# Twelve of 64 comparison blocks of each mixture stage made on GpSimd between its scatters, in a ring of eight

### What does this kernel compute?

```python
capacity = int(math.ceil(T / E * CAPACITY_FACTOR))       # T = 2048 tokens, E = 8: 320
top1_idx = jnp.argmax(probs, axis=-1)
top1_prob = jnp.max(probs, axis=-1)
order = jnp.lexsort((-top1_prob, top1_idx))
sorted_e = top1_idx[order]
start = jnp.cumsum(counts) - counts
pos_in_group = jnp.arange(T) - start[sorted_e]
keep_sorted = pos_in_group < capacity
final_e = jnp.where(keep, top1_idx, 0)                   # dropped tokens go to expert 0
```

### What does the change do?

GpSimd makes the blocks of twelve steps, all plain comparisons, in each mixture stage: three before the first scatter, and then three among the four scatters of each group. VectorE makes the other 52. A new semaphore, `s_bp`, counts GpSimd's blocks, and TensorE waits for it or for VectorE's `s_bf` by step. Both writers wait until TensorE has read the block that was in the ring's place; the ring has eight places, not six.

```diff
-RANK_RING = 6
+RANK_RING = 8
+POOL_STEPS = (6, 10, 14, 17, 26, 30, 33, 39, 46, 49, 55, 58)
+        s_bp = sem("s_bp")
+        def steps_of_pool(f, n):
+            return len(POOL_STEPS) * f + sum(m <= n for m in POOL_STEPS)
+        def steps_of_dve(f, n):
+            return STEPS * f + n + 1 - steps_of_pool(f, n)
...
                 pool.wait_ge(s_zero, 64)
-                for i in range(TILES):
+                def compare(n):
+                    g, j = n // TILES, n % TILES
+                    pool.wait_ge(s_pwc, 4 * f + g + 1)
+                    past(pool, s_rk, STEPS * f + max(0, n - RANK_RING + 1))
+                    pool.tensor_scalar(before[:, n % RANK_RING, :], prow[:, g * HALF:(g + 1) * HALF], r8[:, 2, j:j + 1], None,
+                                       ALU.is_lt if g < j // 4 else ALU.is_le).then_inc(s_bp, 1)
+                def scatter(i):
                     if i % 4 == 0:
                         pool.wait_ge(s_slot, 4 * f + i // 4 + 1)
                     pool.indirect_dma_start(sorted_dram[f][:, :], bass.IndirectOffsetOnAxis(ap=slot[:, i:i + 1], axis=0),
                                             xn[:, i, :], None).then_inc(s_scat, 16)
+                pool.wait_ge(s_dg, 4 * (f + 1))
+                for g in range(4):
+                    first, second, third = POOL_STEPS[3 * g:3 * g + 3]
+                    compare(first)
+                    for c in range(4):
+                        if g > 0:
+                            scatter(4 * (g - 1) + c)
+                        if c == 1:
+                            compare(second)
+                        if c == 2:
+                            compare(third)
+                for i in range(TILES - 4, TILES):
+                    scatter(i)
...
-                    past(dve, s_rk, STEPS * f + max(0, n - RANK_RING + 1))
...
-                    ins.then_inc(s_bf, 1)
+                    if n not in POOL_STEPS:
+                        past(dve, s_rk, STEPS * f + max(0, n - RANK_RING + 1))
...
+                        ins.then_inc(s_bf, 1)
...
-                    pe.wait_ge(s_bf, STEPS * f + n + 1)
+                    if n in POOL_STEPS:
+                        pe.wait_ge(s_bp, steps_of_pool(f, n))
+                    else:
+                        pe.wait_ge(s_bf, steps_of_dve(f, n))
```

More of the change, by code:

```diff
@@ L873, in experts @@
                         dve.wait_ge(s_pwc, 4 * f + g + 1)
-                    past(dve, s_rk, STEPS * f + max(0, n - RANK_RING + 1))
[L876 to L882, removed]
-                    ins.then_inc(s_bf, 1)
+                    if n not in POOL_STEPS:
+                        past(dve, s_rk, STEPS * f + max(0, n - RANK_RING + 1))
+                        pj = prob[:, j:j + 1]
+                        columns = prow[:, g * HALF:(g + 1) * HALF]
+                        if j // 4 == g:
+                            own = (3 - j % 4) * P
+                            ins = dve.scalar_tensor_tensor(before[:, n % RANK_RING, :], columns, pj, tri_tiny[:, own:own + HALF], ALU.subtract, ALU.is_lt)
+                        else:
+                            ins = dve.tensor_scalar(before[:, n % RANK_RING, :], columns, pj, None, ALU.is_lt if g < j // 4 else ALU.is_le)
+                        ins.then_inc(s_bf, 1)
                     if g > 0 and j == 3:
```

### What does the profiler show before the change?

The page is one execution under the profiler, slowest core; times in us unless marked ns, Lnnn a source line. Parts: engine busy times, 40 slices in busy tenths (PEclk is TensorE's granted clock), DMA queues, the critical chain, the costliest instruction groups (busy, mean ns, idle before and its releaser), DMA issues.

```text
span 805.3 us, 11699 instructions
## 1 busy us (share of the span) xinstructions
PE 679.2 (84%) x4283; PEld 368.5 (46%) x4283; DVE 573.9 (71%) x1087; ACT 408.2 (51%) x784; POOL 198.8 (25%) x227
## 2 busy tenths in 40 slices
PE   5398999999999999999886888926678896788990
PEld 3243333343333333334222576813247796356780
DVE  3687888888888988888505963346778777696331
ACT  1134877877777877777863211106645421421210
POOL 5243200000000000000100361543134564145242
PEclk9696999999999999999998999967799999799996
DMA  4320232222233347620000113120000000011304
GB/s 120 49 30 1 35 68 49 48 50 49 51 54 53 54 70 76 59 44 12 2 0 1 30 51 92 33 69 2 0 0 1 1 2 1 0 34 54 92 27 120
DMA packets 42944, 31.99 MB, mean 40 GB/s; under 512 B 10428, under 2 KB 38120, under 8 KB 42888
## 3 DMA queue, kind: packets, MB, share of 16 engines
q1 hardware_dynamic: 38360, 25.53, 17.9%
q0 software_dynamic: 2368, 4.41, 1.8%
q10 hardware_dynamic: 2160, 1.31, 0.6%
HBM read 12.74 MB, written 9.86 MB: 28 GB/s over the span
## 4 chain that ended last, share of the span: by engine, by line
PE 51%; DVE 21%; issue 10%; POOL 7%; ACT 5%; DMA 5%; SPq 1%; ACTq 0%; POOLq 0%; DVEq 0%
PE obank L1406 14%; PE ebank L1392 9%; PE mbank L1369 7%; PE tbank L1392 5%; POOL y_dram L661 4%; DVE xbc L1004 4%; DVE before L882 4%; DVE before L880 2%; ACT probs L1163 2%; DVE stats L727 1%; PE mbank L1416 1%; PE mbank L1545 1%; DVE xn L741 1%; PE mbank L1626 1%; DMA gathered<-y_dram 1%
## 5 line engine op out<-in xcount | busy, mean ns | idle before, releaser
L774 DVE TENSOR_REDUCE negmax<-mbank 128x2 f32<-128x1024 f32 x256 | 302.5, 1221 | 42.6 <-PE mbank L1369 42.3
L1163 ACT ACTIVATE probs<-ebank 128x512 f32<-128x512 f32 x336 | 188.0, 603 | 57.8 <-PE ebank L1392 37.7
L1392 PE MATMUL ebank<-qs,ks 64*128 64x512 f32 x336 | 136.1, 479 | 4.7 <-ACT probs L1163 3.2
L1406 PE MATMUL obank<-probs,values 128*32 128x512 f32 x1024 | 137.9, 611 | 0.0
L1369 PE MATMUL mbank<-ks,qs 33*128 33x512 f32 x512 | 115.5, 436 | 15.5 <-DMA ks<-halves 13.4
L1163 ACT ACTIVATE probs<-tbank 128x512 f32<-128x512 f32 x176 | 106.3, 604 | 13.0 <-PE ebank L1392 11.3
L1392 PEld LDWEIGHTS ebank<-qs,ks 64*128 64x128 f32 x336 | 53.7, 187 | 97.5 <-ACT probs L1163 73.9
L1392 PE MATMUL tbank<-qs,ks 64*128 64x512 f32 x176 | 83.4, 474 | 2.9 <-ACT probs L1163 2.0
L1369 PEld LDWEIGHTS mbank<-ks,qs 33*128 33x128 f32 x512 | 52.5, 190 | 34.9 <-issue 15.5
L1392 PEld LDWEIGHTS tbank<-qs,ks 64*128 64x128 f32 x176 | 33.0, 187 | 53.5 <-ACT probs L1163 49.6
L650 POOL DMA_INDIRECT sorted_dram<-xn,slot x32 | 39.0, 1219 | 69.5 <-DVE slot L867 62.2
(11 more groups left out here) (232 smaller groups left out, 967.4 us busy)
## 6 DMA issues: line engine op xcount, KB each, us to landing
w<-in_L_ffn_W_dram SPq DMA_DIRECT2D x16, 256.0 KB, 4.5
qs<-halves SPq DMA_DIRECT2D x62, 64.0 KB
ks<-halves SPq DMA_DIRECT2D x62, 64.0 KB
sorted_dram<-zeros SPq DMA_DIRECT2D x2, 1120.0 KB, 13.3
y_dram<-y_sb SPq DMA_DIRECT2D x8, 256.0 KB, 2.7
gathered<-y_dram SPq DMA_DIRECT2D x8, 256.0 KB, 3.9
sorted_x<-sorted_dram SPq DMA_DIRECT2D x14, 129.0 KB, 2.4
x<-in_L_attn_a_x_dram SPq DMA_DIRECT2D x2, 512.0 KB, 5.4
```

Of the source, the lines that this page charges most:

```text
L774: dve.tensor_reduce(negmax[:, p % 2, :, h, i], mbank[:, max_item(m) % 2, :].rearrange("p (u n) -> p u n", u=2), AX.X, ALU.max, negate=True ...
L1163: act.activation(probs[:, s % PROB_RING, e % 2, e % 4 // 2 * HALF:(e % 4 // 2 + 1) * HALF], exp_bank[item % 3], ACT.Exp, scale=ATT_SCALE). ...
L1392: pe.matmul(exp_bank[item % 3], ks[k, slot, i * P:(i + 1) * P], qs[k, slot, h * HALF:(h + 1) * HALF], start=True, stop=True).then_inc(s_ef ...
L1406: ins = pe.matmul(bank[6][q:q + VCOLS, :], values_flat[:, v:v + VCOLS], probs[:, s % PROB_RING, u, h * HALF:(h + 1) * HALF], start=(i == 0 ...
```

### How long did it take before?

| what | us |
|---|---|
| time, median of three runs (lowest, highest) | 810.18 (809.68, 810.86) |
| the profiled execution's own time | 807.15 |
| span of the profiled execution | 805.3 |
| TensorE, VectorE, ScalarE, GpSimd busy | 679.2, 573.9, 408.2, 198.8 |
| GpSimd's 32 scatters to the sorted rows, busy | 39.0 |
| VectorE's 96 plain blocks, busy | 39.4 |

### What was predicted before the run?

VectorE was taken to bound the ranking stages: 4.9 us saved a stage against 6 to 6.5 us lost to twelve comparisons, some 1.5 us more a stage, 3 us in all, giving 813 us (805 to 820).

### Faster or slower?

Slower: a run takes 2.4% more time than it did.

The changed kernel takes 828.94 us (828.64 to 830.61, four runs) against 809.93 us (807.95 to 810.86) before, so it is 19 us slower. The ratio over the runs is 1.0242, with an interval of 1.0219 to 1.0266. The profiled execution's span went from 805.3 to 827.0 us. From the first block to the last slots, the first ranking stage went from 36.2 to 45.4 us and the second from 36.0 to 45.9 us. These 19.1 us are as much as the whole loss. The two spans differ by 2.6 us more; between the stages this execution took 227.2 us against 223.8, but the kernel before with nothing changed but the ring took 226.6 us there as well, so that part is not put down to the change.

A forecast was written before the change was run, and what follows sets the result against it.

The forecast's parts named there:

- VectorE sets the pace of the stage before: First ranking stretch of the kernel before: VectorE busy for 33.24 of 33.9 us, TensorE for 29.77.
- Twelve blocks spared are worth 4.9 us a stage: Ranking stages: twelve plain blocks taken off VectorE at 0.41 us each save 4.9 us a stage on the path.
- The comparison takes GpSimd 0.8 us: GpSimd's plain block: estimated at 0.8 us, from its memset (0.44 us for 512) and two-input pass (1.15 us).
- Four scatters and three comparisons take 8.2 us on GpSimd: GpSimd's work for sixteen steps: 8.2 us, against about a quarter of the stretch's 33.9 us (8.5 us).
- TensorE's waits behind the scatters: Ranking stages: TensorE takes blocks in order, so must wait for each block behind a scatter; no size given.
- Each comparison takes 0.5 us from VectorE: Ranking stages: VectorE slowed by GpSimd's comparisons, 0.5 us each; twelve cost 6 to 6.5 us a stage.
- a loss of up to 1.3 us for each GpSimd pass: Eighteen VectorE passes took 14.82 us beside two GpSimd passes, against 12.2 us at 0.68 us a pass.
- the prediction had 3: Both ranking stages: net loss of 3 us in all, some 1.5 us more a stage.

### Why the prediction had the direction right and the size wrong

The main cause of the 19 us: GpSimd is slow at these blocks, 1.80 us each where VectorE takes 0.48, and while it makes one, VectorE loses 0.74 us, more than the 0.41 us that it is spared. That is half of the loss: VectorE is busy for 9.6 us more over the two stages. Put between the scatters, the comparisons also fill GpSimd's queue, so that TensorE gets its blocks late and VectorE waits for TensorE: it is idle for 9.6 us more, the other half. GpSimd's comparisons and scatters are 62% of the chain of waits in the first stage and 39% in the second, where before 60% was VectorE's blocks. Both ranking stages, 36.2 and 36.0 us before, take 45.4 and 45.9 us. That the comparisons by themselves are enough for such a loss was shown by a run; how the loss divides into halves is read from the trace.

- **VectorE sets the pace of the stage before.** Right: it is busy 34.5 of 36 us in each stage, and its blocks lead the chain of waits.
- **Twelve blocks spared are worth 4.9 us a stage.** Right as a sum, but nothing of it arrives. VectorE's busy time in the two stages rose from 34.5 us each to 38.0 and 40.6 us, with 52 blocks instead of 64.
- **The comparison takes GpSimd 0.8 us.** Wrong by more than a factor of two: 1.80 us on average, and 1.58 us even where VectorE made no block beside it. The prediction put it below GpSimd's two-input pass over the same shape, 1.15 us, as it has one input; it was dearer. The Trainium skill's GPSIMD Engine Reference, section 3.1, gives 769 ns for 512 elements at best; no comparison in this trace took less than 1.57 us.
- **Four scatters and three comparisons take 8.2 us on GpSimd, about what sixteen steps take in the kernel before.** This was the step that cost most. With the comparison's true length such a group took 10.65 us on GpSimd, not 8.2, where before the groups followed each other at 8.2 to 9.5 us. The prediction named TensorE's waits behind the scatters, but its sum had no term for them. TensorE's weight loads waited 14.6 us over both stages for GpSimd's blocks, and VectorE, behind TensorE, stood idle 5.9 and 3.7 us more a stage: 9.6 us that the sum put at nothing, of some 16 us between the 813 us predicted and the time measured. With the scatters put behind all comparisons, the weight loads' waits for GpSimd's blocks fell to 1.7 us and the stages to 37.1 and 38.7 us; that order also made a comparison cheaper for VectorE, so the waits alone were not taken out by a run.
- **Each comparison takes 0.5 us from VectorE.** The mechanism was right, the size too small. With the same comparisons written where nobody reads them, VectorE making all 64 blocks and TensorE waiting for it alone, the kernel took 834.42 us, more than with the change, while a ring of eight alone took 811.17 us. The size was 0.74 us in the changed kernel and 0.90 us with the blocks unread. The prediction read a loss of up to 1.3 us for each GpSimd pass from eighteen VectorE passes taken together, and cut it to 0.5 for a comparison. Taken one by one, two of these passes took 1.41 us where one without GpSimd beside it took 0.74, so 0.67 us were lost for each GpSimd pass, near to what came. It fell to 0.49 us, or 0.44 us unread, where the scatters had been moved behind all comparisons. So VectorE lost 9.6 us net over the two stages where the prediction had 3; with no scatter in between, the stages were longer by 0.9 and 2.7 us.
- **The Trainium skill on this.** "SBUF — State Buffer", section "Who interferes with whom", says that VectorE's passes in a two-port mode, and against a GpSimd instruction that reads SBUF also those with two inputs in SBUF, contend with GpSimd for a port pair, and that the one which comes first keeps the other out for its whole instruction. The trace agrees that both forms of block slow down beside a comparison. On the whole instruction it agrees once and mostly not. The block from 725.28 us took 2.23 us beside the comparison from 725.64 to 727.22 us, which is 1.75 us more than undisturbed and no less than that comparison's 1.58. But VectorE finished a block at 455.11 us, within the comparison from 454.13 to 455.71 us, and on average it lost 0.44 to 0.90 us for comparisons of 1.8 to 2.0 us.
- **The clock, which the prediction left out.** TensorE's granted clock was 0.85 in the two stages instead of 1.00, between its levels of 2.4 and 1.2 GHz, after it had stood idle for GpSimd's blocks; at the lower level eight products of the dense expert took 2.05 us instead of 1.14. With extra products put into these waits, the clock was 1.00 and 0.96 and the time 828.66 us against 828.94. So it follows from the waits, and what it cost lies within VectorE's 9.6 us of waiting for TensorE. The stages with these products were 3 us shorter in all and the whole time was not; as the products take time themselves, this is no upper limit on what the clock cost.

### What carries over to other kernels?

Work handed from VectorE to GpSimd is worth it only if a GpSimd instruction costs VectorE less, while it runs, than the work it is spared; here it was 0.74 us against 0.41. Measure that with the GpSimd instructions left in and their results unread: it takes the dependencies out and leaves the sharing (834.42 us here, against 828.94 with the results read). And where a consumer takes blocks in order, the helper's whole queue for a group, scatters and all, has to fit into the time of a group, or the helper becomes the path: here it was 10.65 us where 8.2 to 9.5 were to be had.

### What was not expected of the hardware?

- GpSimd's comparison of a 128 x 512 float32 tile with a scalar per partition took 1.57 us at least and 1.80 us on average, and 1.58 us with no block of VectorE beside it; that is longer than its two-input pass over the same shape (1.15 us on average).
- A comparison that stands between scatters takes twice as much from VectorE as one with the scatters behind all comparisons (0.90 against 0.44 us with the blocks unread), although the scatters themselves take nothing from it: beside a scatter a block took 0.47 us. Within the changed kernel it was 0.87 us among the scatters and 0.49 us ahead of them. Why was not settled.
